# Packed loads, taps spread by TensorE, step size by halves, and new engine orders in a two-layer scan and attention kernel

### What does this kernel compute?

```python
# layer 0 mixer, per batch b of 4; hidden = context (256 x 128), z = normalised x
x   = einsum('bld,ed->bel', hidden, in_proj_w)
x   = silu(causal_conv(x, conv_w, taps=4) + conv_b)
dt_low, Bm, Cm = split(einsum('bdl,ed->bel', x, x_proj_w))
dt  = softplus(einsum('brl,dr->bdl', dt_low, dt_proj_w) + dt_proj_b)
A   = -exp(A_log)
def step(state, inp):
    d, b, c, u = inp
    dA = exp(d[..., None] * A)
    state = state * dA + (d * u)[..., None] * b[:, None, :]
    y = einsum('bdn,bn->bd', state, c)
    return (state, y)
y = (scan(step) + D * x) * silu(z)
# layer 0 feed-forward (256 -> 1024 -> 256), ternary weights, 8-bit activations
inter = silu(bitlinear(x, w_gate)) * bitlinear(x, w_up)
x = x + h_bitlinear(inter, w_down)          # Hadamard transform, then bitlinear
# layer 1 mixer
q = ctx @ Wq.T + bq; k = ctx @ Wk.T + bk
x = x + normalised(x) @ softmax(q @ k.T).T
# layer 1 feed-forward, layer norm before each ternary product, gelu between them
```

### What does the change do?

Small inputs are packed into one array and loaded in one transfer; the identity matrix and the two attention weights are packed into another, which ScalarE's queue issues together with the taps. The taps come as one row and TensorE spreads them over the partitions by a product with ones, after ten products on ones. The convolution goes tap by tap over both halves. For batch 0 the step size is made by halves. Weight loads wait for the first inputs. The weight sums and the softmax bias move from ScalarE to VectorE, as does the first drive product. The logarithm gets its own buffer, and the relu part of the step size is a call of its own. All five order strings are new.

```diff
+GV = 1
+WARM = 10
 PE_ORDER = """
-sm_qk 0, sm_qk 1, sm_energy 0, sm_energy 1, conv 0, sm_turn 0, xdbl 0, sm_qk 2, sm_turn 1, dt_rows 0,
+warm, taps, conv 0, sm_qk 0, xdbl 0, sm_qk 1, dt_rows 0, sm_energy 0, sm_energy 1, conv 1, sm_turn 0, sm_qk 2,
...
 ACT_ORDER = """
-sm_bias 0, sm_bias 1, sm_exp 0, sm_exp 1, silu_u 0, sm_copy 0, exp_a, copy_xd 0, sm_bias 2, exp_dt 0,
-sm_copy 1, sm_exp 2, ln_dt 0, silu_u 1, decay 0 0, decay 0 1, weight_abs 0, decay 0 2, sm_bias 3, weight_abs 1,
+silu_u 0, copy_xd 0, exp_a, exp_dt 0, relu_dt 0, sm_exp 0, sm_exp 1, ln_dt 0, decay 0 0, decay 0 1, sm_copy 0,
+silu_u 1, decay 0 2, sm_copy 1, decay 0 3, copy_xd 1, sm_exp 2, exp_dt 1, relu_dt 1, decay 0 4, silu_z 0,
...
 DVE_ORDER = """
-sm_max 0, w_conv, sm_max 1, sm_norm 0, sm_norm 1, z_stats 0, z_stats 1, sm_max 2, lost 0, diag_d, a_neg,
-eye_bf16, sm_norm 2, softplus 0, dt_u 0, scan 0 0, read_out 0 0, scan 0 1, read_out 0 1, scan 0 2,
+w_conv, z_stats 0, eye_bf16, weight_abs 0, sm_bias 0, z_stats 1, z_stats 2, diag_d, a_neg, sm_bias 1, sm_max 0,
+lost 0, sm_max 1, weight_abs 1, sm_norm 0, softplus 0, sm_norm 1, dt_u 0, drive 0 0, weight_abs 2, scan 0 0,
+sm_bias 2, read_out 0 0, scan 0 1, sm_max 2, read_out 0 1, scan 0 2, scan 0 3, sm_bias 3, read_out 0 2,
+read_out 0 3, weight_abs 3, sm_norm 2, lost 1, scan 0 4, weight_abs 4, weight_scales 0, read_out 0 4,
...
 SP_ORDER = """
-load_ctx 0, load_qk, load_ctx 1, load_conv, load_ctx 2, load_x 1, load_weight 1, load_small, load_eye,
+load_pack, load_dtw, load_ctx0, load_x0, load_ctx, load_weight 0, load_x, load_weight 1, store_bc 0,
...
-        LNB = WB
+        LNB = sb("LNB", [P, T, L])
-        CW = Z[:, 0, :, :]
+        CWROW = sb("CWROW", [1, TAPS, D])
...
+        def pieces(b):
+            return [(0, 1), (1, 2)] if b == 0 else [(0, 2)]
...
             def load_weight(i):
+                sync.wait_ge(d_pack, 16)
+                sync.wait_ge(d_ctx0, 16)
+                sync.wait_ge(d_eyeqk, 16)
                 src = (wgate, wup, wdown, wfc, wproj)[i]
...
+            def warm():
+                pe.wait_ge(s_ones, 1)
+                for i in range(WARM):
+                    pe.matmul(FREE[2][:, 0:P], ONES[:, :], ONES[:, :], start=True, stop=True)
+
+            def taps():
+                pe.wait_ge(d_cw, 16)
+                pe.wait_ge(s_ones, 1)
+                for k in range(TAPS):
+                    mm = pe.matmul(HP[:, 0, k, :], ONES[0:1, :], CWROW[0:1, k, :], start=(k % 2 == 0), stop=True,
+                                   skip_group_check=True)
+                    if k % 2:
+                        mm.then_inc(s_cw, 1)
...
-                for c in range(T):
-                    for k in range(TAPS):
-                        mm = pe.matmul(PB[:, c * L:(c + 1) * L], WCONV[:, k, c * P:(c + 1) * P],
-                                       CT[:, b, k:k + L], start=(k == 0), stop=(k == TAPS - 1))
+                for k in range(TAPS):
+                    pe.wait_ge(s_wconv, k // 2 + 1)
+                    for c in range(T):
+                        mm = pe.matmul(PB[:, c * L:(c + 1) * L], WCONV[:, k, c * P:(c + 1) * P], CT[:, b, k:k + L],
+                                       start=(k == 0 and c == 0), stop=(k == TAPS - 1), skip_group_check=True)
...
             def ln_dt(b):
-                act.wait_ge(s_lost, b + 1)
-                act.activation(LNB[:, :, :], WB[:, :, :], ACT.Ln).then_inc(s_ln, 1)
+                if b > 0:
+                    act.wait_ge(s_dt, 2 * b)
+                for lo, hi in pieces(b):
+                    act.wait_ge(s_w1e, 2 * b + hi)
+                    act.activation(LNB[:, lo:hi, :], WB[:, lo:hi, :], ACT.Ln).then_inc(s_ln, hi - lo)
...
-            def weight_abs(i):
-                act.wait_ge(d_w[i], 16)
-                if i:
-                    act.wait_ge(s_wabs, i)
-                act.activation(WABS, weight_src(i), ACT.Abs,
-                               accum_out=WSUM[:, i:i + 1]).then_inc(s_wabs, 1)
...
+            act.dma_start(CWROW[:, :, :], convw).then_inc(d_cw, 16)
+            act.dma_start(EYEQK[:, :, :], eyeqk).then_inc(d_eyeqk, 16)
...
             def w_conv():
+                dve.wait_ge(d_pack, 16)
+                for i in range(2):
+                    dve.wait_ge(s_cw, i + 1)
+                    dve.tensor_tensor(WCONV[:, 2 * i:2 * i + 2, :], HP[:, 0, 2 * i:2 * i + 2, :],
+                                      INW.unsqueeze(1).to_broadcast([P, 2, D]), ALU.mult).then_inc(s_wconv, 1)
...
+            def drive(b, s):
+                g, c = STEPS * b + s, s % T
+                dve.wait_ge(s_dtu, 2 * b + c + 1)
+                dve.wait_ge(d_b[0], 16)
+                dve.tensor_tensor(G[:, g % NG, :, :], BS[:, 0, :, :],
+                                  DTU[:, b % 2, c, :].unsqueeze(1).to_broadcast([P, NQ, L]),
+                                  ALU.mult).then_inc(s_gv, 1)
...
+            def sm_bias(b):
+                dve.wait_ge(s_pqk, b + 1)
+                dve.wait_ge(d_pack, 16)
...
+                for i in range(2):
+                    dve.tensor_scalar(QK[:, i, :], R[b % 2][:, i * L:(i + 1) * L], BQK[:, i:i + 1], None, ALU.add)\
+                        .then_inc(s_qk, 1)
...
+            def weight_abs(i):
+                dve.wait_ge(d_w[i], 16)
+                dve.tensor_reduce(WSUM[:, i:i + 1], weight_src(i), AX.X, ALU.add,
+                                  apply_absolute_value=True).then_inc(s_wabs, 1)
```

More of the change, by code:

```diff
@@ new lines @@
+silu_u 1, decay 0 2, sm_copy 1, decay 0 3, copy_xd 1, sm_exp 2, exp_dt 1, relu_dt 1, decay 0 4, silu_z 0,
+silu_u 2, ln_dt 1, sm_copy 2, decay 0 5, decay 0 6, copy_xd 2, sm_exp 3, weight_sign 3, weight_sign 4,
+decay 0 7, relu_dt 2, decay 1 0, sm_copy 3, weight_sign 1, decay 1 1, weight_sign 0, exp_dt 2, ln_dt 2,
+decay 1 2, silu_z 1, gate_silu 0 0, gate_silu 0 1, gate_silu 0 2, gate_silu 0 3, decay 1 3, copy_x 0 0,
+copy_x 0 1, decay 1 4, decay 1 5, quant_y 0 0, quant_y 0 1, copy_x 0 2, copy_x 0 3, weight_sign 2, decay 1 6,
@@ new lines @@
+quant_y 0 2, quant_y 0 3, copy_q2 0 0, copy_q2 0 1, decay 1 7, copy_x2 0, decay 2 0, copy_x3 0, decay 2 1,
+gelu 0 0, gelu 0 1, gelu 0 2, gelu 0 3, copy_h 0 0, copy_h 0 1, copy_h 0 2, copy_h 0 3, gate_silu 1 0,
+decay 2 2, decay 2 3, gate_silu 1 1, gate_silu 1 2, gate_silu 1 3, silu_z 2, silu_u 3, copy_x 1 0, copy_x 1 1,
+decay 2 4, decay 2 5, copy_xd 3, quant_y 1 0, quant_y 1 1, copy_x 1 2, copy_x 1 3, exp_dt 3, relu_dt 3,
+decay 2 6, decay 2 7, quant_y 1 2, quant_y 1 3, ln_dt 3, copy_q2 1 0, copy_q2 1 1, copy_x2 1, decay 3 0,
@@ new lines @@
+copy_x3 1, decay 3 1, gelu 1 0, gelu 1 1, gelu 1 2, gelu 1 3, decay 3 2, copy_h 1 0, decay 3 3, gate_silu 2 0,
+copy_h 1 1, gate_silu 2 1, copy_h 1 2, gate_silu 2 2, copy_h 1 3, gate_silu 2 3, decay 3 4, copy_x 2 0,
+copy_x 2 1, decay 3 5, quant_y 2 0, quant_y 2 1, copy_x 2 2, copy_x 2 3, decay 3 6, decay 3 7, quant_y 2 2,
+quant_y 2 3, copy_q2 2 0, copy_q2 2 1, silu_z 3, copy_x2 2, copy_x3 2, gelu 2 0, gelu 2 1, gelu 2 2,
+gate_silu 3 0, gelu 2 3, gate_silu 3 1, copy_h 2 0, gate_silu 4 0, copy_h 2 1, copy_h 2 2, gate_silu 4 1,
@@ new lines @@
+sm_bias 2, read_out 0 0, scan 0 1, sm_max 2, read_out 0 1, scan 0 2, scan 0 3, sm_bias 3, read_out 0 2,
+read_out 0 3, weight_abs 3, sm_norm 2, lost 1, scan 0 4, weight_abs 4, weight_scales 0, read_out 0 4,
+weight_scales 1, softplus 1, sm_max 3, scan 0 5, scan 0 6, read_out 0 5, read_out 0 6, sm_norm 3,
+weight_center 0, dt_u 1, scan 0 7, read_out 0 7, weight_center 2, scan 1 0, gate_y 0, read_out 1 0, rows_x1 0,
+weight_center 1, quant1 0, fix_q1 0, scan 1 1, times_up 0 0, read_out 1 1, times_up 0 1, z_stats 3,
@@ new lines @@
+times_up 0 2, scan 1 2, times_up 0 3, lost 2, read_out 1 2, scan 1 3, read_out 1 3, scales2 0 0, scan 1 4,
+read_out 1 4, quant2 0 0, scales2 0 1, scan 1 5, quant2 0 1, read_out 1 5, scan 1 6, rows_x2 0, read_out 1 6,
+softplus 2, scan 1 7, rows_x3 0, read_out 1 7, dt_u 2, range3 0 0, range3 0 1, gate_y 1, hidden_stats 0 0,
+scan 2 0, rows_x1 1, quant1 1, read_out 2 0, fix_q1 1, hidden_stats 0 1, hidden_mean 0 0, hidden_stats 0 2,
+scan 2 1, read_out 2 1, hidden_stats 0 3, hidden_mean 0 1, times_up 1 0, range4 0 0, rows_out 0 0, scan 2 2,
@@ new lines @@
+range4 0 1, times_up 1 1, rows_out 0 1, times_up 1 2, times_up 1 3, read_out 2 2, scan 2 3, read_out 2 3,
+scales2 1 0, scan 2 4, scan 2 5, read_out 2 4, read_out 2 5, scales2 1 1, scan 2 6, quant2 1 0, quant2 1 1,
+lost 3, scan 2 7, softplus 3, rows_x2 1, read_out 2 6, read_out 2 7, rows_x3 1, dt_u 3, gate_y 2, range3 1 0,
+range3 1 1, rows_x1 2, scan 3 0, scan 3 1, read_out 3 0, quant1 2, read_out 3 1, fix_q1 2, scan 3 2,
+hidden_stats 1 0, hidden_stats 1 1, times_up 2 0, hidden_stats 1 2, times_up 2 1, read_out 3 2,
@@ new lines @@
+hidden_mean 1 0, times_up 2 2, hidden_stats 1 3, scan 3 3, times_up 2 3, hidden_mean 1 1, read_out 3 3,
+scan 3 4, range4 1 0, rows_out 1 0, scales2 2 0, scan 3 5, read_out 3 4, read_out 3 5, quant2 2 0, scales2 2 1,
```

(53 more changed lines are left out.)

316 lines of the change are left out of this document (133 added, 183 removed).

### Where does the old version spend its time?

One profiled execution on the slowest core, in us unless ns is written; L12 is line 12 of the kernel. 1 busy time (PEld: TensorE's weight loads), 2 busy tenths in 40 slices (PEclk: granted clock), 3 DMA queues, 4 the chain that ended last, 5 costly groups with the idle time before them and its releaser, 6 DMA issues.

```text
span 317.9 us, 3861 instructions
## 1 busy us (share of the span) xinstructions
PE 245.2 (77%) x1048; PEld 166.8 (52%) x1052; DVE 256.0 (81%) x473; ACT 203.3 (64%) x376; POOL 194.2 (61%) x157
## 2 busy tenths in 40 slices
PE   3886555886569767669789785777988978899896
PEld 3654443563157644337367563433766733587565
DVE  0545999987889888987579999898899968887755
ACT  2699999999486766739158856547852444426170
POOL 0036998895999477995099817949993340220331
PEclk9999776899795999897999979899999999999999
DMA  5949742710102314140003050430200000000001
GB/s 137 339 165 362 284 170 57 231 66 1 66 3 70 132 66 132 37 163 0 0 1 144 24 186 14 136 133 0 69 0 1 33 2 0 0 3 16 0 3 49
DMA packets 9734, 26.21 MB, mean 82 GB/s; under 512 B 2024, under 2 KB 4208, under 8 KB 9072
## 3 DMA queue, kind: packets, MB, share of 16 engines
q1 hardware_dynamic: 9712, 25.96, 23.8%
HBM read 24.78 MB, written 1.18 MB: 82 GB/s over the span
## 4 chain that ended last, share of the span: by engine, by line
PE 35%; DVE 23%; issue 15%; POOL 14%; ACT 7%; DMA 4%; SPq 1%; DVEq 0%; POOLq 0%; ACTq 0%
PE R L700 6%; PE R L607 6%; DVE HP L1000 6%; POOL G L1287 5%; POOL PR L1297 4%; PE Y L480 3%; DVE Z L1010 3%; DMA BS<-bc 3%; PE R L674 3%; PE R L444 2%; PE R L583 2%; DVE XM L1088 2%; PE R L688 2%; ACT SG L818 1%; PE R L597 1%
## 5 line engine op out<-in xcount | busy, mean ns | idle before, releaser
L1287 POOL TENSOR_TENSOR G<-BS,DTU 128x1024 f32<-128x1024 f32 x32 | 75.2, 2369 | 8.9 <-DVE DTU L933 8.9
L1000 DVE TENSOR_TENSOR_SCAN HP<-HP,G 128x1024 f32<-128x1024 f32 x32 | 72.8, 2287 | 3.4 <-ACT HP L772 3.4
L772 ACT ACTIVATE HP<-DT,ANEG 128x255 f32<-128x255 f32 x128 | 53.1, 464 | 0.1
L1297 POOL TENSOR_TENSOR PR<-Z 128x512 f32<-128x512 f32 x32 | 40.8, 1285 | 5.9 <-PE Y L480 3.8
L480 PE MATMUL Y<-PR,EYE 128*128 128x256 f32 x128 | 38.8, 446 | 7.0 <-POOL PR L1297 7.0
L1010 DVE TENSOR_TENSOR Z<-CS,HP 128x1024 f32<-128x1024 f32 x32 | 38.6, 1214 | 0.9 <-POOL PR L1297 0.4
L480 PEld LDWEIGHTS Y<-PR,EYE 128*128 128x128 f32 x128 | 27.5, 224 | 16.7 <-POOL PR L1297 11.7
L674 PE MATMUL R<-WFC,X3T 128*128 128x512 f32 x52 | 27.8, 661 | 10.3 <-ACT HG L866 7.4
L1266 POOL TENSOR_TENSOR RS<-VE,MHALF 128x2 f32<-128x2 f32 (+1 forms) x15 | 10.1, 674 | 40.4 <-DVE VE L1034 36.2
L700 PE MATMUL R<-WPR,HT 128*128 128x256 f32 x112 | 27.4, 401 | 1.3 <-ACT HT L876 0.7
L607 PE MATMUL R<-HAD,XTS 128*128 128x256 f32 x112 | 27.3, 399 | 0.5 <-ACT XTS L825 0.5
(11 more groups left out here) (217 smaller groups left out, 537.7 us busy)
## 6 DMA issues: line engine op xcount, KB each, us to landing
BS<-bc SPq DMA_DIRECT2D x16, 512.0 KB, 4.8
CS<-bc SPq DMA_DIRECT2D x16, 512.0 KB, 4.5
X<-in_x SPq DMA_DIRECT2D x4, 256.0 KB, 5.9
HA<-in_wup SPq DMA_DIRECT2D x1, 1024.0 KB, 8.2
HG<-in_wdown SPq DMA_DIRECT2D x1, 1024.0 KB, 7.8
XM<-in_wgate SPq DMA_DIRECT2D x1, 1024.0 KB, 4.8
WFC<-in_wfc SPq DMA_DIRECT2D x1, 1024.0 KB, 9.8
WPR<-in_wproj SPq DMA_DIRECT2D x1, 1024.0 KB, 7.3
```

The lines of the kernel that those rows point to most:

```text
L772: i = act.activation(HP[:, g % 2, n, 1:L], DT[:, b % 2, c, 1:L], ACT.Exp, scale=ANEG[:, c, NQ * q + n:NQ * q + n + 1])
L1000: dve.tensor_tensor_scan(hh, hh, G[:, g % NG, :, :].rearrange("p n l -> p (n l)"), 0.0, ALU.mult, ALU.add).then_inc(s_scan, 1)
L1287: pool.tensor_tensor(G[:, g % NG, :, :], BS[:, n % NBC, :, :], DTU[:, b % 2, c, :].unsqueeze(1).to_broadcast([P, NQ, L]), ALU.mult).then_i ...
L1297: pool.tensor_tensor(PR[:, g % 2, :, :], Z[:, g % NZ, 0:2, :], Z[:, g % NZ, 2:4, :], ALU.add).then_inc(s_pair, 1)
```

### How long did it take before?

| item | value |
| --- | --- |
| median of three runs | 319.87 us |
| time of the profiled execution | 319.74 us |
| its span in the profile | 317.9 us |
| mean granted TensorE clock | 0.934 |
| TensorE matmul busy | 245.2 us, 77% |
| VectorE busy | 256.0 us, 81% |
| ScalarE busy | 203.3 us, 64% |
| GpSimd busy | 194.2 us, 61% |
| drive products on GpSimd | 32, 75.2 us |
| scans on VectorE | 32, 72.8 us |
| pair sums on GpSimd | 32, 40.8 us |
| decays on ScalarE | 128, 53.1 us |
| chain that ended last, by engine | TensorE 35%, VectorE 23%, waits that nothing shown explains 15%, GpSimd 14%, ScalarE 7%, DMA 4% |

### What did the forecast say?

The prediction took a chain of loads and small operations as the bound before the first scan, then VectorE. It summed 320 - 6 + 6 - 10 = 310 us, 8 times in 10 between 301 and 319 us.

### Did it help?

New time over old: 1.0305, so slower.

The change makes the kernel slower: 329.34 us, median of four runs (328.93 to 330.17), against 319.39 us for the kernel before beside it, a ratio of 1.0305 with a 95% interval of 1.0231 to 1.038. In the profiled execution the span grows from 317.9 to 327.1 us, 9.2 us; that execution itself took 329.25 us.

The account below looks back on a forecast made before the run.

Parts of the forecast that it names:

- the 6 us to be won before the first scan: Start of the kernel: the first scan comes near 25 us instead of 31.09, 6 us earlier.
- the 6 us to be lost between the scans: VectorE's nearly full stretch, 30 to 70 us: two moved sums and two softmax biases add 6 us.
- the 10 us to be won later: After the full stretch: 10 us of VectorE's later gaps are filled, as ScalarE loses work and scans interleave with feed-forward steps.
- The convolution can start at about 5 us: minus 7: Before the first scan: taps as one row, spread by TensorE, start the convolution near 5 us instead of 12.19, minus 7.
- near 25 us: Forecast start of the first scan, 6 us earlier than the 31.09 us before.
- can wait for a weight there: plus 2 to 4: Before the first scan: VectorE's first weight sum and two softmax biases, with a possible weight wait, add 2 to 4 us.
- no longer stands before the first decay: minus 2: ScalarE before the first scan: the second silu and its table load leave the first decay's way, minus 2 us.
- Plus 6 there: VectorE's full stretch, 30 to 70 us: two sums of 2.4 us and two biases of about 0.8 us, plus 6.
- I take 10 us of VectorE's later gaps as filled: After 70 us, where VectorE has gaps (34.90 of 40 us busy): less waiting and interleaved scans win 10 us.
- is the same work: Feed-forward tail after 250 us: the same work, with no gain or loss entered in the sum.
- The rival: Full VectorE takes moved sums before the scans, later steps slip: 320 us or slightly more; within 2% 0.28, slower 0.10.

### Why was the prediction wrong?

The main cause of the 9.95 us loss: the change puts more work between the eight scans of the first sequence, where VectorE, ScalarE and GpSimd had only 0.7 to 2.2 us of room in 30.3. From the first of them to the eighth it takes 42.7 us instead of 30.3, with VectorE busy 38.56 us instead of 28.98; in a second trace of the same lists it was busy 39.10 of 39.74 us. VectorE's own list is then the limit.

Added up step by step, each time over the kernel before run beside: the changed parts in the old lists, sums and biases left on ScalarE, cost 4.1 us (322.78 against 318.72), and the eight scans take 30.3 us as before; with sums and biases moved to VectorE it is 6.9 us (325.62); with the new start as well 10.8 us (329.42 against 318.6); with all lists new 9.95 us. So 6 to 7 of the 10 us lie between the scans. The step of the new start is clear of the noise; that of the move is not quite, but the rows agree with it.

The remaining 4 us are the changed parts themselves. With the taps loaded again instead of spread by TensorE, no products on ones and the first contexts loaded ahead, that kernel took 321.1 us, 0.65% (0.12 to 1.18%) above the kernel before. This is no more than a hint at the taps, since the intervals overlap (0.52 to 2.11% without these three edits); of the taps alone the runs show 5 us in that start (326.0 with tap products, 321.1 with the load). Two causes share the stretch between the scans:

- The moved sums. A sum takes 2.26 to 2.29 us on VectorE. With the old lists, moving sums and biases there lengthened the eight scans from 30.3 to 34.6 us and the kernel from 322.8 to 325.6 (these two intervals overlap a little).
- The new start. It brings the first convolution and step size forward and leaves softmax, convolutions and the next step size to run between the scans. It adds the rest up to 42.7 us and brings the kernel to 329.3; some 2.8 us of it are one pair of softmax scalings that took 3.46 us beside GpSimd's work and 0.62 alone. Old lists from the first scan on did not undo it (329.4 us, eighth scan at 71.83 against 71.54 us): there VectorE was busy 36.3 us of the stretch and stood 5.15 us for ScalarE's decays, behind softmax exponentials and a silu. The engine that is late differs, the displaced work is the same.

They are not additive: with the new lists and the sums on ScalarE the kernel took 336.1 us, for then ScalarE was full (9.94 of 10 us at 50 to 60 us). The filled engine only changes.

In the prediction's own terms, by the traces: the 6 us to be won before the first scan were 2.2 in the profiled execution, the 6 us to be lost between the scans were 12.4, and the 10 us to be won later were 1.0 (4.7 won up to the last scan, 3.7 lost behind it). That gives the 9.2 us by which the span grew. Point by point:

- "The convolution can start at about 5 us: minus 7", and the first scan "near 25 us". This step failed. The convolution started at 7.14 us, behind the products on ones and the tap products, and took 5.38 us instead of 3.68, since the granted clock fell to 0.50 under it. The first scan came at 28.85 us, 2.2 us earlier instead of 6; in the second trace of the same start, with slower tap products, it came at 31.39 and nothing was won. The reading was wrong, too. Timeline of the kernel before (rows between are left out):

```profile
3.98 0.43 SPq L366 DMA_DIRECT2D Z<-in_convw  x1
10.25 0.69 DVE L949 TENSOR_REDUCE NMX<-R 128x2 f32<-128x512 f32 x1 [9.08 <-PE R L497]
11.22 1.13 PE L497 MATMUL R<-HT 128*128 128x256 f32 x4 [1.01 <-ACT HT L782]
```

The broadcast load of the taps, issued at 3.98 us, landed 4.9 us later, at 8.9. What the tap product, at 10.85 us, stood behind was a row maximum in VectorE's list that waited for TensorE. And TensorE had softmax products to do until 12.35 us, so the load and the tap product, over at 12.07, cost nothing. The change brought the convolution forward only by putting these products behind it. With the taps loaded, the products on ones gone and the softmax products first again, the convolution started at 11.60 us, and that kernel was 5 us faster than the one with tap products in the same lists (321.1 against 326.0 us).
- VectorE, with the first weight sum before the first scan, "can wait for a weight there: plus 2 to 4". The size was about right, the reason was not. VectorE did wait 3.03 us for the first weight, but the bias behind that sum needed a product that ended only at 13.39 us, 0.9 us before the sum. The first scan was held by the third sum, which stands in front of it too: it ran until 28.93 us, with the scan's operands ready at 27.05. With the sums on ScalarE the first scan came 1.9 us sooner.
- The second silu "no longer stands before the first decay: minus 2". It was moved, not removed: it ran at 30.56 us behind a table load, and another load, at 33.77 us, stood before the next decays.
- "Plus 6 there", for two sums and two biases in the full stretch. This is the step that decided. The size of the sums was right (2.4 us estimated, 2.3 measured), and with the old lists, where two sums and one bias lie between the scans, these cost 4.4 us. But the stretch grew by 12.4, since the new start also moved preparation into it, which the sum left out: it counted what came before the first scan as gained, and not where the displaced work went.
- "I take 10 us of VectorE's later gaps as filled", and the tail "is the same work". This step failed as well. The new lists won 4.7 us between the eighth and the last scan and lost 3.7 in the tail. VectorE's busy time at 90 to 130 us rose only from 34.90 to 36.20 of 40 us. The tail is the same work in other lists, and that was not the same time; what in them costs is not settled (with the two extra table loads of ScalarE taken out the tail was 72.9 us against 70.8, no shorter).
- The rival, a full VectorE that takes the sums in front of the scans, named the right engine, but priced it at 320 us, as it left out the same displaced work.

### What carries over to other kernels?

An operation brought forward in an engine's list pushes another one back: follow the one that is displaced, and price it where it lands. Where two or three engines are full in the same stretch, moving work from one to another only moves the limit, and each operation set between two steps of a chain on a full engine costs its full length (4.2 us of work, 4.4 us of time here). And before a load is shortened, look whether the consumer's engine was free when it landed; here it was not, and the work that replaced the load stood in its way.

### What did the runs show of the hardware?

TensorE's products had two lengths, and a product with one partition took as long as one with 128. The eight tap products (one partition, 256 columns each) took 1.99 to 2.19 us in five of the nine kernels that have them and 3.78 in four. Eight products of 256 columns on all 128 partitions took 3.78 us as well when they were TensorE's first work, as in the kernel before:

```profile
4.89 3.78 PE L490 MATMUL R<-CT,WQK 128*128 128x256 f32 x8 [4.89 <-DMA BQK<-in_bk]
```

Four such products took 1.03 to 1.13 us at a granted clock of 1.00 and 2.04 to 2.08 at 0.50, so the 3.78 us are those of the lower of the two levels (1.2 GHz). The profile's clock says 1.00 at such a start, but it says so also from 0 to 1 us, before TensorE had done anything; there the level is read from the lengths.

The low level went with the tap products. In the kernel after the clock was 0.50 from 7.9 to 11.2 us, 0.8 us behind them, although TensorE had been busy almost without a gap since 1.03 us, with products on ones, tap products and the convolution's first taps. In four of the five kernels with the shorter tap products it fell within 0.9 us of their end; in the fifth, with the same start, it did not, and the convolution took 3.69 us. In three of the four with the longer ones the first group of products that is short throughout starts at 14.9 us, and in the fourth, where two softmax products went ahead of the tap products, at 22.3; in the kernel that differs from this fourth one by loading the taps it starts at 10.6. These are one trace each, and what in the small products goes with the lower clock was not tried.

VectorE's scalings of a tile in SBUF were stretched while GpSimd worked. Timeline of the kernel after:

```profile
84.92 4.69 POOL L1353 TENSOR_TENSOR G<-BS,DTU 128x1024 f32<-128x1024 f32 x2 [0.82 <-DMA BS<-bc]
85.04 4.72 DVE L1112 TENSOR_SCALAR XN<-X,MV,RS 128x256 f32<-128x256 f32 x2
```

The two normalisations took 4.72 us beside two drive products of 4.69 us, which had started 0.12 us before them; in the kernel before they took 0.73 us in front of the drive. They end together, on the chain that ended last, so new lists changed the length of an instruction by what they set beside it. A pair of softmax scalings at 66.43 us took 3.46 us likewise. The Trainium skill, page "SBUF — State Buffer", section "Who interferes with whom", says that VectorE in some modes, which such scalings can enter, needs the port pair that it shares with GpSimd, that the pair is held for a whole instruction, and that the other engine then blocks fully; the trace agrees, with 4.72 us against 0.73.
